# Cross-attention, then a routed feed-forward layer: a program of its own for the first attention batch, with TensorE turning two tiles of probabilities

### What is the reference?

```python
def attention(h, context):                 # h = _layernorm(x)
    q = (h @ Wq + bq).reshape(b, s, 16, 128)
    k = (context @ Wk + bk).reshape(b, se, 4, 128)
    v = (context @ Wv + bv).reshape(b, se, 4, 128)
    q, k = _rmsnorm(q, qn_w), _rmsnorm(k, kn_w)
    scores = einsum('bhsd,bhed->bhse', q, repeat(k, 4)) / sqrt(128) + mask
    probs = softmax(scores)
    out = einsum('bhse,bhed->bhsd', probs, repeat(v, 4))
    return out.reshape(b, s, 2048) @ Wo

x = x + attention(_layernorm(x), ctx)
x = x + routed_ffn(_layernorm(x))          # selection, attention and MLP over 256 rows
```

### Which lines change?

The first attention batch no longer goes through `attend`: each engine has a function `first_batch` that lists its work in an order of its own. The probabilities of quads 0 and 1 are turned by TensorE (`turn_p`), their high part is copied by ScalarE and their rest is computed by VectorE out of the same bank, without VectorE's turn, the four DMAs and the subtraction on GpSimd. The value's rest (`v_low`) and the query norms change places on GpSimd, and the last key batch's norm is cut in three and laid between other work. The first quad of the query bias is loaded early into a spare place, and the loads of the x rows of batches 1 and 2 and the last store of keys move.

In the diff below, lines of `attend` and of the places where only the name `first` goes are cut.

```diff
@@ -183,6 +183,7 @@
         wq_raw = [raw[0][:, i, :].rearrange("p (c d) -> p c d", c=DC) for i in range(2)]
         wo_raw = [raw[1][:, i, :] for i in range(2)]
         k_nrm = raw[0][:, 2, :].rearrange("p (g d) -> p g d", g=NKV)
+        bq_first = raw[0][:, 3, :]
         p_tr = raw[1][:, 0, :].rearrange("p (j h s) -> p j h s", j=4, h=QUAD)
         pT_in = [raw[1][:, 1 + i, :].rearrange("p (i h s) -> p i h s", i=4, h=QUAD) for i in range(2)]
         q_tr = q_nrm[:].rearrange("p h d -> p (h d)").rearrange("p (j h s) -> p j h s", j=4, h=QUAD)
...
@@ -623,6 +625,8 @@
                 else:
                     store_v(b - 1)
                 load_weights(b + 1)
+                if b == 2:
+                    spread(bq_first, bq[0:W]).then_inc(first_bias_loaded, 16)
                 if b == NB - 3:
 
                     sp.wait_ge(c_turned, NB - 1)
@@ -638,12 +642,13 @@
                 sp.dma_start(v_lo[:].bitcast(fp32), k_store[0:P, :]).then_inc(k_loaded, 16)
 
             key_weights_over(sp)
-            spread(bq_row[:, 0:W], bq[0:W]).then_inc(first_bias_loaded, 16)
+            spread(bq_row[:], bq).then_inc(kv_bias_loaded, 16)
             sp.wait_ge(k_stored, 64 * (NB - 2))
             load_first_k()
+            sp.wait_ge(x_turned, 1)
+            load_x(1)
             store_v(NB - 2)
             store_k(NB - 2)
-            spread(bq_row[:, W:NH * HD], bq[W:NH * HD]).then_inc(kv_bias_loaded, 16)
 
             def load_v(b):
                 sp.dma_start(v_raw[:], v_store[bass.ds(b * P, P), :].rearrange("(j d) n -> d j n", j=4)
@@ -654,11 +659,8 @@
             weights_over(sp)
             sp.dma_start(mask[:], attn_mask.rearrange("a s t -> (a s) t")).then_inc(const_loaded, 16)
             load_v(0)
-            sp.wait_ge(x_turned, 1)
-            load_x(1)
             sp.dma_start(x_res[:], x_rows[0:S, :]).then_inc(res_loaded, 16)
             store_v(NB - 1)
-            store_k(NB - 1)
 
             def store_h(b):
                 sp.wait_ge(h_made, b + 1)
...
                                  q_tr[32 * i:32 * i + 32].rearrange("d j h s -> d j (h s)")
                                  ).then_inc(qT_loaded, 16)
 
+            def first_batch():
+                sp.wait_ge(kT_hi_done, 1)
+                sp.wait_ge(kT_lo_done, 1)
+                load_k(1)
+                sp.wait_ge(x_turned, 2)
+                load_x(2)
+                store_k(NB - 1)
+                keys_over(sp)
+                spread(wr_row[:], w_router).then_inc(wr_loaded, 16)
+                sp.wait_ge(kv_w_hi, DC)
+                sp.wait_ge(kv_w_lo, DC)
+                sp.dma_start(raw[0][:], PIECES[0]).then_inc(raw_loaded[0], 16)
+                sp.wait_ge(v_hi_done, 1)
+                sp.wait_ge(v_lo_done, 1)
+                load_v(1)
+                load_q(NQUAD, 0)
+                load_p(PE_TURNED, 0)
+
...
@@ -828,15 +842,24 @@
                 return stat[:, :].unsqueeze(2).to_broadcast([P, stat.shape[1], width])
 
 
-            def kv_batch(b):
+            def k_root(b):
                 pool.wait_ge(k_squared, b + 1)
                 rsqrt(k_ss[:], k_rs[:], eps_head[:], k_summed, k_rooted, b + 1)
+
+            def k_norm(b):
                 pool.wait_ge(k_rooted, b + 1)
                 wait(pool, k_turned, b)
                 pool.tensor_tensor(k_nrm, k_row[:], per_head(k_rs, HD), ALU.mult).then_inc(k_normed, 1)
+
+            def k_weigh(b):
                 pool.wait_ge(k_normed, b + 1)
                 pool.tensor_tensor(k_nrm, k_nrm, k_gain[:].unsqueeze(1).to_broadcast([P, NKV, HD]),
                                    ALU.mult).then_inc(k_weighted, 1)
+
+            def kv_batch(b):
+                k_root(b)
+                k_norm(b)
+                k_weigh(b)
 
             pool.wait_ge(k_gain_made, 1)
             with pool.Fori(0, NB - 2) as b:
@@ -889,10 +912,22 @@
 
             x_norm_stat(0)
             kv_batch(NB - 2)
-            kv_batch(NB - 1)
+            k_root(NB - 1)
             q_norm(0)
+            k_norm(NB - 1)
             k_low(0, v_lo[:].bitcast(fp32))
             weights_over(pool)
+
+            def first_batch():
+                q_norm(1)
+                x_norm_stat(1)
+                k_weigh(NB - 1)
+                q_norm(2)
+                v_low(0)
+                q_norm(3)
+                keys_over(pool)
+                x_norm_stat(2)
+                q_norm(4)
 
             def gather_rows(j):
...
@@ -1110,11 +1137,11 @@
                 copy(by_head(qT_hi), qT_in[par].rearrange("p i h s -> p h i s")).then_inc(qT_hi_done, 1)
 
             def p_high(t, par):
-                act.wait_ge(pT_loaded, 64 * (t + 1))
+                act.wait_ge(pT_loaded, 64 * (t + 1 - PE_TURNED))
                 wait(act, mixed, t)
                 copy(by_head(pT_hi), pT_in[par].rearrange("p i h s -> p h i s")).then_inc(pT_hi_done, 1)
 
-            def last_p_high(t):
+            def turned_p_high(t):
                 act.wait_ge(p_turned, t + 1)
                 wait(act, mixed, t)
                 copy(pT_hi[:], b_pT[:]).then_inc(pT_hi_done, 1)
@@ -1146,38 +1173,50 @@
 
             weights_over(act)
 
+            def first_batch():
+                q_high(0)
+                squares(1)
+                v_high(0)
+                q_high(1)
+                squares(2)
+                exps(0, True)
+                x_high(1)
+                q_high(2)
+                p_norm(0)
+                squares(3)
+                turned_p_high(0)
+                exps(1, True)
+                keys_over(act)
+                o_high(0)
+                p_norm(1)
+                q_high(3)
+                squares(4)
+                turned_p_high(1)
+                exps(2)
+                p_norm(2)
+                squares(5)
+                k_high(1)
+
             def attend(b, kind="loop"):
-                first, last, has_old, has_far = ages(kind)
+                last, has_old, has_far = ages(kind)
                 for i in range(NQUAD):
                     t = NQUAD * b + i
...
-                        keys_over(act)
-                    if i == 2 and not first:
+                    if i == 2:
                         v_high(b)
-                    if not (first and i < NQUAD - 1):
-                        o_high(t - 3)
-                    if first:
-                        q_high(t)
-                    else:
-                        loaded_q_high(t, i % 2)
-                    if first and i < NQUAD - 1:
-                        squares(t + 1)
-                    if not (first and i == 0):
...
@@ -1423,7 +1462,7 @@
                 low(xT_lo[:].rearrange("p c t -> p (c t)"), b_xT[:],
                     xT_hi[:].rearrange("p c t -> p (c t)")).then_inc(xT_lo_done, 1)
 
-            def q_bias(t, quad, bank=b_q):
+            def q_bias(t, quad, bank=b_q, bias=bq_row[:]):
                 dve.wait_ge(q_projected, t + 1)
 
                 if isinstance(t, int) and t <= NQUAD:
@@ -1431,7 +1470,7 @@
                 else:
                     dve.wait_ge(q_turned, t)
                 dve.tensor_tensor(q_row[:].rearrange("p h d -> p (h d)"), bank[:],
-                                  bq_row[:, quad * W:(quad + 1) * W], ALU.add).then_inc(q_biased, 1)
+                                  bias[:, quad * W:(quad + 1) * W], ALU.add).then_inc(q_biased, 1)
 
             def q_low(t):
                 dve.wait_ge(qT_hi_done, t + 1)
...
@@ -1537,13 +1576,16 @@
             key_rows(NB - 1)
             k_turn(NB - 2)
             dve.wait_ge(first_bias_loaded, 16)
-            q_bias(0, 0, b_y)
+            q_bias(0, 0, b_y, bq_first)
+            value_rows(NB - 1)
             weights_low(NB - 1, 1)
-            value_rows(NB - 1)
-            k_turn(NB - 1)
             weights_over(dve)
             dve.wait_ge(kv_bias_loaded, 48)
             q_bias(1, 1)
+            q_low(0)
+            x_statistics(1)
+            dve.wait_ge(x_stats, 2)
+            x_moments(1)
             dve.wait_ge(const_loaded, 64)
 
...
@@ -1565,33 +1607,63 @@
                                   ALU.add).then_inc(idx_made, 1)
                 dve.tensor_copy(pos_idx[j][:], b_xT[:, BPJ:BPJ + 1]).then_inc(idx_made, 1)
 
+            def first_batch():
+                q_bias(2, 2, b_y)
+                x_norm(1)
+                s_mask(0)
+                s_sum(0)
+                q_low(1)
+                s_max(0)
+                k_turn(NB - 1)
+                q_bias(3, 3)
+                p_invert(0)
+                x_low(1)
+                q_low(2)
+                s_mask(1)
+                s_sum(1)
+                s_max(1)
+                x_statistics(2)
+                dve.wait_ge(x_stats, 3)
+                x_moments(2)
+                turned_p_low(0)
+                q_bias(4, 0, b_y)
+                p_invert(1)
+                s_mask(2)
+                keys_over(dve)
+                o_low(0)
+                s_sum(2)
+                q_low(3)
+                s_max(2)
```

(120 more changed lines are left out.)

46 lines of the change are left out of this document (14 added, 32 removed).

### What does the profiler show before the change?

The page is one execution under the profiler, slowest core; times in us unless marked ns, Lnnn a source line. Parts: engine busy times, 40 slices in busy tenths (PEclk is TensorE's granted clock), DMA queues, the critical chain, the costliest instruction groups (busy, mean ns, idle before and its releaser), DMA issues. The chain is left out here.

```text
span 807.2 us, 14089 instructions
## 1 busy us (share of the span) xinstructions
PE 755.4 (94%) x3664; PEld 625.9 (78%) x3664; DVE 603.7 (75%) x1065; ACT 535.0 (66%) x1850; POOL 598.3 (74%) x625
## 2 busy tenths in 40 slices
PE   6999986999999999999999999999777799989997
PEld 5888864888888888888888888888656577877886
DVE  4788765688998898898898899898657687844122
ACT  4544536787888888888888788788733355645340
POOL 2677764687888888888888888888847297657981
PEclk9999998999999999999999999999988899999999
DMA  7777753445545545545545444544525665323620
GB/s 255 218 213 224 223 179 106 105 98 127 131 112 133 134 103 137 137 106 130 134 118 128 126 122 121 136 116 112 149 94 201 209 196 172 118 88 102 209 82 27
DMA packets 126480, 113.61 MB, mean 141 GB/s; under 512 B 12464, under 2 KB 91696, under 8 KB 126448
## 3 DMA queue, kind: packets, MB, share of 16 engines
q1 hardware_dynamic: 125872, 111.40, 48.9%
q0 software_dynamic: 576, 1.84, 0.7%
HBM read 63.90 MB, written 17.30 MB: 101 GB/s over the span
## 5 line engine op out<-in xcount | busy, mean ns | idle before, releaser
L962 POOL TENSOR_TENSOR wp_lo<-raw,wp_hi 128x512 fp32r<-128x512 f32 x88 | 114.0, 1330 | 38.8 <-ACT wp_hi L1032 38.8
L1137 ACT ACTIVATE p_row<-s_row,neg_max 128x128 f32<-128x128 f32 x256 | 99.8, 394 | 23.0 <-DVE neg_max L1462 23.0
L1911 PE MATMUL b_y<-wo_hi,oT_hi 128*128 128x512 f32 x256 | 105.1, 410 | 6.6 <-DVE oT_lo L1347 6.6
L1913 PE MATMUL b_y<-wo_hi,oT_lo 128*128 128x512 f32 x256 | 102.5, 400 | 0.0
L1912 PE MATMUL b_y<-wo_lo,oT_hi 128*128 128x512 f32 x256 | 102.3, 399 | 0.0
L1911 PE MATMUL b_q<-wq_hi,xT_hi 128*128 128x512 f32 x244 | 95.8, 393 | 0.0
L1912 PE MATMUL b_q<-wq_lo,xT_hi 128*128 128x512 f32 x244 | 95.4, 391 | 0.0
L1913 PE MATMUL b_q<-wq_hi,xT_lo 128*128 128x512 f32 x244 | 95.1, 390 | 0.0
L910 POOL TENSOR_TENSOR pT_lo<-raw,pT_hi 128x512 fp32r<-128x512 f32 x62 | 80.6, 1300 | 18.5 <-ACT pT_hi L1032 17.3
L1052 ACT ACTIVATE sq_junk<-q_row 128x128 bf16<-128x128 f32 x256 | 75.1, 295 | 6.7 <-DVE q_row L1433 6.7
L1144 ACT ACTIVATE p_row<-p_row,p_inv 128x128 f32<-128x128 f32 x248 | 78.7, 388 | 0.5
(11 more groups left out here) (378 smaller groups left out, 2287.5 us busy)
## 6 DMA issues: line engine op xcount, KB each, us to landing
raw<-raw SPq DMA_DIRECT2D x248, 64.0 KB, 2.2
raw<-q_nrm SPq DMA_DIRECT2D x120, 64.0 KB, 2.2
q_in<-q_nrm SPq DMA_DIRECT2D x120, 64.0 KB, 2.2
cx<-in_ctx_dram SPq DMA_DIRECT2D x16, 256.0 KB, 3.2
raw<-in_L_xattn_Wq_dram SPq DMA_DIRECT2D x16, 256.0 KB, 3.1
raw<-in_L_xattn_Wo_dram SPq DMA_DIRECT2D x16, 256.0 KB, 3.4
v_store<-v_out SPq DMA_DIRECT2D x16, 256.0 KB, 3.3
k_store<-k_tr SPq DMA_DIRECT2D x64, 64.0 KB, 2.0
```

Of the source, the lines that this page charges most:

```text
L962: last = pool.tensor_tensor(wp_lo[n % NSLOT][:, c, :], raw[RAW_OF[n]][:, c, :], wp_hi[n % NSLOT][:, c, :].bitcast(fp32), ALU.subtract)
L1137: e = act.activation(place, row, ACT.Exp, bias=neg_max[:, h:h + 1], accum_out=p_sum[:, h:h + 1])
L1911: pe.matmul(dst, left[0], right[0], start=start, stop=False)
L1913: return pe.matmul(dst, left[1], right[0], start=False, stop=stop)
```

### How fast was the old version?

| | us |
|---|---|
| median of three timed launches | 809.82 |
| lowest and highest | 808.22 and 810.36 |
| the profiled execution | 809.07 |
| its span in the profile | 807.2 |
| TensorE busy in it | 755.4 |
| VectorE, ScalarE, GpSimd busy | 603.7, 535.0, 598.3 |

### Did it help?

New time over old: 0.9953, so close to no change.

| | before, us | changed, us |
|---|---|---|
| median of nine timed launches each | 809.82 | 805.5 |
| lowest and highest | 807.26 and 811.47 | 803.75 and 810.24 |
| the profiled execution | 809.07 | 810.24 |
| its span in the profile | 807.2 | 808.3 |

The ratio is 0.9953, with a 95% interval of 0.9935 to 0.9972: 3.8 us faster, between 2.3 and 5.3; the two medians themselves lie 4.3 us apart.

The account below looks back on a forecast made before the run. TensorE was taken to bound the attention stage; 11.2 us idle + 1.2 clock - 1.3 for two turns - 4.1 idle left = 7.0 us gained, giving 802.8 us, range 799.3 to 808.3.

Parts of the forecast that it names:

- TensorE bounds the attention stage: Attention stage: TensorE is busy all 20 us of a steady stretch, so ending the first batch sooner saves nearly as much.
- Idle time of 11.2 us falls to 4.1 us: First batch: TensorE idles 11.2 us before five instructions (2.45, 0.78, 1.12, 1.23, 5.63 us); 4.1 us is left for remaining waits.
- the query turn's wait: First batch on TensorE: a query turn still waits for its norm, within the 4.1 us left idle.
- the projection's: First batch on TensorE: batch 1's projection still waits for turned x rows behind exponentials, within the 4.1 us.
- the mix's: First batch on TensorE: the first mix still waits for two copies, within the 4.1 us left idle.
- The order of GpSimd makes the longest gap: First batch: GpSimd waits 6.63 us for the value's high part, delaying later work; TensorE's longest gap, 5.63 us, comes from this.
- the 5.63 us: First batch: TensorE's longest idle gap before the change, put down to the order of GpSimd.
- Two turns cost up to 1.3 us: First batch: the change adds two turns on TensorE, at most 0.66 us each, 1.3 us.
- The clock would give back 1.2 us: Behind the longest gap of the first batch the clock is down, mean 0.66; some 1.2 us are lost so.
- TensorE had no gap just behind the batch: Just behind the first batch: TensorE had no gap, so later stages pass the 7.0 us gain on whole.

### Why the forecast had the right direction and was too large

The main cause of the measured gain is that two things were done together in the first batch: TensorE turns the probabilities of its first two quads, and the orders on ScalarE and GpSimd let the value's parts and the query norm be there by then. With both, the first mix comes 31.3 us after the turn of the first batch's x rows, instead of 36.5, and TensorE's idle time there is 4.1 us instead of 11.2. With the new order alone the kernel took 810.6 us (ratio 1.0008, 0.9995 to 1.0021), with the turns alone in the old order 811.0 us (1.0031, 1.0014 to 1.0049), and with both 805.5 us (0.9953, 0.9935 to 0.9972), in a repetition 804.4 us. Each of the two parts was run alone in one placing only: in the new order without the turns, ScalarE normalises the second quad's probabilities behind the first mix, and in the old order with the turns, TensorE reaches them only behind a projection. That no other placing of one part would gain is not shown.

The gain is not spread over the batch. Up to the turn of the next batch's x rows, where TensorE has done the same work in both kernels, the changed kernel is 1.1 us behind: its gaps are 0.5 us shorter, and a fall of the clock takes 1.6 us. From there to the first mix it needs 7.8 us instead of 14.2. So the moved loads and the key norm in three parts had brought nothing by then; with the query bias loaded in parts besides (803.9 us), TensorE was 1.9 us ahead of before at this point.

The time of 802.8 us was forecast, with a range of 799.3 to 808.3 that holds the measured 805.5; the gain of 7.0 us was some 2.5 us too large. Point by point, what was forecast and what came:

- TensorE bounds the attention stage, so that what is saved in the first batch is saved at its end. Right: of 4.5 us at the second quad's output product 4.4 are there at the last batch's, in the repetition 5.0.
- Idle time of 11.2 us falls to 4.1 us. The sum is right: 4.1 us are left. The parts are right in part: the query turn's wait (2.03 us), the projection's (0.94) and the mix's (0.47) were named, without a size for each, and the 0.69 us before the first scores were not, so that the close agreement is partly luck.
- The order of GpSimd makes the longest gap. Half right. In the kernel before, the copy of the turned probabilities began at 131.19 us and the mix at 136.09; between the same two steps there are 2.12 us in the new order without TensorE's turns. So GpSimd's order held the first mix for some 2.8 us (an estimate from these three numbers), and the other half of the 5.63 us is the path of the probabilities itself, VectorE's turn, four DMAs and the copy. With the order mended alone the first mix came only 1.1 us earlier and the gap before it was still 5.06 us: the four DMAs were issued over 3.46 us instead of 2.53, and the copy began 1.7 us later than before, counted from the turn of the first x rows.
- Two turns cost up to 1.3 us. They cost some 0.9 us: a turn is followed 0.35 us later by the next matmul, and about 0.1 us is lost behind it. The 0.60 us of its row overlap with the row behind it, so they are not what the turn takes of the engine.
- The clock would give back 1.2 us. This step failed. The fall behind the first mix did go, and it had cost 1.5 us: from 136.09 to 139.50 us before there are 3.41 us for a mix, a query turn and three products, which take 1.95 us at full clock in the changed kernel (130.75 to 132.70 us). But a fall of the same size came back behind the 2.03 us gap before the second query turn: from 118.17 to 121.58 us the turn and six products take 3.41 us, against 1.83 us for the same work at 131.56 us. So the term is a loss of 0.1 us. The fall came in all five traces that had this gap of 2.0 us. With the query bias loaded in parts (803.9 us) the gap was 1.56 us, the granted clock stayed 1.00 in its one trace, and the second quad's output product came 1.4 us sooner. The gap's length doesn't decide it alone: before, none followed the 2.45 us ahead of the first query turn.
- TensorE had no gap just behind the batch, so that nothing would be given back. This step failed too. The gain at the second mix was 6.2 us, and 1.7 us of it went by the output product behind it: VectorE made the inverse of the third quad's sums behind the turn of the next batch's queries, ScalarE waited 1.86 us for it, and TensorE 1.54 us for ScalarE's and VectorE's copies. With the inverse ahead of that turn (804.3 us) the gap was 0.47 us, and 1.1 us came back in the trace. The forecast had looked for a gap in the trace of before. There the inverse stood behind the same turn, but TensorE came so late that it never waited; in the changed kernel the second mix came 6.2 us earlier and the inverse only 1.5 us (39.7 us after the turn of the first x rows instead of 41.2).

The sum with measured terms: 7.1 us of idle time less, 0.9 us for the turns, 0.1 for the clock and 1.5 for the new gap, 4.6 us; the traces show 4.5 us at the second quad's output product and 4.4 at the end of the attention stage, and the timed runs 3.8 us (2.3 to 5.3) and, repeated, 5.0 (3.2 to 6.8). The forecast of 7.0 us lies beyond both.

The changed kernel's own first trace shows a span of 808.3 us, more than the 807.2 of before. In the repetition the span is 799.9 us. Of the 8.4 us between these two traces of one kernel 3.1 lie in a fall of the clock in the feed-forward layer: from its scores to the projection behind them there are 13.3 us with the clock at 0.50 from 655 to 660 us, and 10.2 us with the clock at 1.00 in the repetition, as before. Another 3.8 us lie between the end of the attention stage and these scores, where the clock was granted lower too (0.91 against 1.00 from 630 to 655 us); what else was lost there is open. The Trainium skill says in "TensorE: Matmul & The Clock Gate", section "Part 1: The HAM clock gate (the "warmup" mystery)", that the gate runs free of the kernel and that the count of slow matmuls varies between runs of one kernel. The two traces agree: 0.50 and 1.00 for the same work.

What held the second query turn is only partly settled. The 1 MB load of the query bias, issued just ahead, landed 6.3 us after its issue, and VectorE waited 4.89 us for the store of values behind it. With the load behind that store (803.4 us) the wait fell to 2.17 us, but the bias itself came 1.62 us late and the gap stayed 2.04 us. The Trainium skill, "DMA: Bandwidth & Descriptors", section "Queues, rings and completion order", has each DMA engine take descriptors of a ring in order; the store that lands late behind the megabyte agrees with that, but no run here measures the queue by itself. The rest of the gap is the chain from bias to turned query over ScalarE and GpSimd, 4.6 us in this variant. What the bias in parts and the inverse first would bring together was not run.

### What carries over to other kernels?

When an instruction waits for a value that is late for two reasons, removing one can show little of what it is worth: here 1.1 us at the first mix, and nothing in the time. Go through the other inputs of the waiting instruction and price the gap that each would leave by itself. Turning through a matmul saves four transfers, but it puts the tile's next writer behind whatever stands ahead of the turn on TensorE, so the order there has to be changed with it: in the old order ScalarE waited 3.12 us for the turn. An order laid out for one path of a value can be wrong for another, so a variant that takes one part out tests its own placing too. A gap that the new order leaves should be given the price of a slow clock behind it as well, and the first waits behind the changed stretch should be looked for in the new order, not in the old trace.

### What did the runs show of the hardware?

A gap of 2.0 us before the second query turn was followed by the low clock in all five traces that had it (1.11 or 1.12 us for the turn, against 0.60 to 0.66 at the full clock), and the 1.56 us gap at the same place, in one trace, was not. But a gap of 1.27 us was followed by a fall too (0.79 us for the product), with the turns in the old order, and before the change one of 2.45 us was not (0.63 us for the turn), nor one of 2.90 us with the turns in the old order (0.47 us for the product). A 1 MB broadcast load took 6.3 us from issue to landing, and 7.7 us when it was issued behind three transfers of 256 KB. Four 64 KB transfers that put a turned tile in place took 2.5 to 3.5 us of issue alone, where TensorE's turn of the same tile takes 0.35 us of the engine and some 0.1 us behind it.
